# Layer 1's attention: dividing the heads by product sums, and adding its output bias on GpSimd

**Profile.** One profiled execution on the slowest core, in us unless ns is written; L12 is line 12 of the kernel. 1 busy time (PEld: TensorE's weight loads), 2 busy tenths in 40 slices (PEclk: granted clock), 3 DMA queues, 4 the chain that ended last, 5 costly groups with the idle time before them and its releaser, 6 DMA issues. The chain is left out here.

```text
span 1188.8 us, 22954 instructions
## 1 busy us (share of the span) xinstructions
PE 1069.7 (90%) x6913; PEld 764.1 (64%) x6914; DVE 896.4 (75%) x2320; ACT 578.6 (49%) x1268; POOL 699.2 (59%) x979
## 2 busy tenths in 40 slices
PE   7999886888888899999999997999999999999643
PEld 5666574555555678957777766779966666666413
DVE  3999866788898668677788887667667777777395
ACT  2555443555555334455455553235445555554564
POOL 2555553666578764378766778844237677775203
PEclk7999996799889799999999999999999999999755
DMA  7997020000000016500000000025300000000002
GB/s 199 379 398 288 1 82 1 1 2 1 2 19 23 30 57 161 161 16 22 21 22 18 26 19 28 30 68 140 94 8 21 21 19 19 19 8 1 1 0 71
DMA packets 71551, 74.10 MB, mean 62 GB/s; under 512 B 9866, under 2 KB 57492, under 8 KB 71316
## 3 DMA queue, kind: packets, MB, share of 16 engines
q1 hardware_dynamic: 65300, 60.13, 15.8%
q0 software_dynamic: 6144, 12.64, 3.6%
HBM read 26.97 MB, written 45.78 MB: 61 GB/s over the span
## 5 line engine op out<-in xcount | busy, mean ns | idle before, releaser
L783 POOL TENSOR_TENSOR arena<-arena,zinv 128x1024 f32<-128x1024 f32 (+1 forms) x128 | 215.6, 1685 | 106.8 <-DVE zinv L1383 106.0
L1298 DVE TENSOR_REDUCE nmax<-S 128x16 f32<-128x1024 f32 (+1 forms) x128 | 138.8, 1084 | 101.9 <-PE S L2020 98.8
L2020 PEld LDWEIGHTS OX<-arena,pT 128*128 128x128 f32 x1280 | 151.6, 193 | 45.5 <-issue 44.9
L2020 PE MATMUL OX<-arena,pT 128*128 128x128 f32 x1280 | 166.3, 282 | 5.8 <-ACT pT L1072 5.7
L2020 PE MATMUL S<-arena,xT 128*128 128x512 f32 (+1 forms) x320 | 161.1, 602 | 1.1 <-ACT arena L1042 0.8
L1072 ACT ACTIVATE pT<-PT 128x512 f32<-128x512 f32 x224 | 124.6, 596 | 64.8 <-PE PT L2235 64.2
L2235 PE MATMUL PT<-ident,arena 128*128 128x128 f32 x896 | 132.5, 292 | 19.4 <-POOL arena L783 18.7
L2235 PEld LDWEIGHTS PT<-ident,arena 128*128 128x128 f32 x896 | 105.3, 148 | 54.6 <-POOL arena L783 37.9
L1358 DVE TENSOR_REDUCE zsum<-arena 128x16 f32<-128x1024 f32 (+1 forms) x128 | 137.7, 1076 | 0.0
L1349 DVE TENSOR_TENSOR arena<-S,nmax 128x1024 f32<-128x1024 f32 (+1 forms) x128 | 136.0, 1063 | 0.0
L1001 ACT ACTIVATE arena<-arena 128x1024 f32<-128x1024 f32 (+1 forms) x128 | 120.7, 943 | 6.9 <-DVE arena L1349 6.9
(11 more groups left out here) (374 smaller groups left out, 2324.6 us busy)
## 6 DMA issues: line engine op xcount, KB each, us to landing
x_sorted<-q_in SPq DMA_DIRECT2D x37, 387.0 KB, 4.8
y_sorted<-q_in SPq DMA_DIRECT2D x37, 384.0 KB, 4.7
arena<-x_sorted SPq DMA_DIRECT2D x62, 129.0 KB, 2.3
y_sorted<-arena SPq DMA_DIRECT2D x62, 128.0 KB, 2.1
x<-in_x SPq DMA_DIRECT2D x4, 512.0 KB, 7.8
out<-x SPq DMA_DIRECT2D x8, 256.0 KB, 2.3
moe_flat<-y_sorted,pos POOLq DMA_INDIRECT x96, 2.6
moe_flat<-in_L_gate_up_T SPq DMA_DIRECT2D x1, 1280.0 KB, 6.8
```

What stands on the lines that cost most here:

```text
L783: pool.tensor_tensor(pr, pr, z, ALU.mult).then_inc(s.probs_done, 1)
L1298: dve.tensor_reduce(nmax[:, p, 0:H], S[p][:, 0:W].rearrange("p (h k) -> p h k", h=H), AX.X, ALU.max, negate=True).then_inc(s.max_done, 1)
L2020: return pe.matmul(out, lhsT, rhs, start=start, stop=stop)
```

**Old kernel.**

| | us |
|---|---|
| runs | 1184.3, 1190.56, 1193.06 (median 1190.56) |
| the profiled execution, its own time | 1190.58 |
| its span, first to last instruction | 1188.8 |
| outside of the span | 1.8 |
| layer 1's attention, first to last residual (L1307) | 212.08 to 400.96 |

**Reference program.**

```python
x = x + tanh(g_xattn[1]) * L1(layernorm(x), ctx_768)

def L1(x, y):                      # H, D = 16, 8
    q, k, v = (heads(x @ wq + bq), heads(y @ wk + bk), heads(y @ wv + bv))
    scores = einsum('bhqd,bhkd->bhqk', q, k) / sqrt(D)
    attn = softmax(scores, axis=-1)
    out = einsum('bhqk,bhkd->bhqd', attn, v)
    return out.reshape(B, Sq, 128) @ wo + bo
```

**Change tried.** In layer 1 alone, the probabilities are no longer divided before they are turned. `turn` works on the exponentials as they are and waits for ACT's exponential alone. `heads1` is followed by eight more products of the same shape, with a constant `v1_ones` of zeros and ones in the place of the values. They put into `GV[:, P:2P]` the sum of each head's exponentials, once for each of its 8 output rows. DVE takes the reciprocal of those 128 x 128 sums and multiplies the head outputs by it, straight from `GV` to `attnT`, at the start of the next step, ahead of `score_max`. `output1` waits for that. DVE's `zsum` and `zinv`, POOL's L783 and ACT's L1084 fall away in layer 1.

The bias product in `output1` falls away too. POOL scales `bo` by the gate once and adds it to x, one tile of 128 x 128 per step, for tile t+3 in step t, once the tile's normalised rows are made. DVE's residual waits for it.

Semaphores are renamed (`zinv_done` and `attn_evac` into `sums_applied`, `bias0_added` into `bias_added`), and the counts of layers 2 and 3 are shifted by `soft0`; what these layers do is unchanged. The diff, cut to its core:

```diff
         self.small = dh < KEYS
+        self.soft0 = TILES * (l - (l > 1))
...
+        v1_ones = sb("v1_ones", [P, 64])
...  POOL, step
-                    if is_tile(n):
-                        done(pool, s.zinv_done, a.tile0 + n)
+                    if is_tile(n) and not a.small:
+                        done(pool, s.sums_applied, a.tile0 + n)
                         pr = probs[:, (r + 1) % 4, 0:a.H * KEYS].rearrange("p (h k) -> p h k", h=a.H)
...
+                    m = t + 3
+                    if a.l == 1 and is_tile(m):
+                        pool.wait_ge(s.xn_done, a.tile0 + m + 1)
+                        if m == 0:
+                            pool.wait_ge(s.bias_added, BATCHES + 1)
+                        pool.tensor_tensor(x[:, m, :], x[:, m, :], bo_in[:, 1, :], ALU.add).then_inc(s.bias_added, 1)
...  POOL, ahead of layer 1
             pool.memset(v1, 0.0).then_inc(s.v1_zeroed, 1)
+            pool.memset(v1_ones[:, :], 0.0).then_inc(s.v1_zeroed, 1)
+            pool.wait_ge(s.v1_zeroed, 2)
+            for e in range(2):
+                for half in range(2):
+                    pool.memset(v1_ones[64 * e:64 * e + 64, 48 * half + 8 * e:48 * half + 8 * e + 8], 1.0).then_inc(s.v1_zeroed, 1)
+                    pool.wait_ge(s.v1_zeroed, 3 + 2 * e + half)
...
+            pool.wait_ge(s.small_loaded, SMALL)
+            pool.tensor_scalar(bo_in[:, 1, :], bo_in[:, 1, :], tg[:, 1:2], None, ALU.mult).then_inc(s.bias_added, 1)
             pool.wait_ge(s.m_evac, ATTN[2].mn0)
...  ACT, step
-                    if a.small and is_tile(t):
-                        done(act, s.attn_done, t)
-                        done(act, s.out_done, a.tile0 + t - 2)
-                        act.activation(attnT[:, r % 2, :], GV[:, 0:P], ACT.Copy).then_inc(s.attn_evac, 1)
...  DVE, step
+                    if a.small and is_tile(t - 1):
+                        heads = attnT[:, (r + 3) % 2, :]
+                        dve.wait_ge(s.attn_done, t)
+                        done(dve, s.out_done, a.tile0 + t - 3)
+                        dve.reciprocal(heads, GV[:, P:2 * P]).then_inc(s.head_sums_inverted, 1)
+                        dve.wait_ge(s.head_sums_inverted, t)
+                        dve.tensor_tensor(heads, GV[:, 0:P], heads, ALU.mult).then_inc(s.sums_applied, 1)
                     if a.small:
                         score_max()
...
                         if a.small:
+                            dve.wait_ge(s.bias_added, BATCHES + 1 + t)
                             dve.scalar_tensor_tensor(out=xt, in0=GV[:, 0:P], scalar=tg[:, 1:2], in1=xt,
...
-                    if is_tile(n):
+                    if is_tile(n) and not a.small:
                         T, p, j = a.tile0 + n, (r + 1) % 2, (r + 1) % 4
                         dve.wait_ge(s.exp_done, T + 1)
                         dve.tensor_reduce(zsum[:, p, 0:H], probs[:, j, 0:W].rearrange("p (h k) -> p h k", h=H), AX.X,
...
-                    if is_tile(t + 1):
-                        dve.wait_ge(s.sum_done, T + 1)
-                        done(dve, s.probs_done, T - 2)
-                        dve.reciprocal(zinv[:, p, 0:H], zsum[:, p, 0:H]).then_inc(s.zinv_done, 1)
+                    if is_tile(t + 1) and not a.small:
+                        dve.wait_ge(s.sum_done, a.soft0 + t + 2)
+                        done(dve, s.probs_done, a.soft0 + t - 1)
+                        dve.reciprocal(zinv[:, p, 0:H], zsum[:, p, 0:H]).then_inc(s.sums_applied, 1)
...  PE, step
                         out = GV[:, 0:P]
-                        pe.wait_ge(s.attn_evac, t)
-                        mm(out, ones[0:1, :], bo_in[0:1, 1, :], stop=False)
-                        mm(out, attnT[:, (r + 1) % 2, :], wo1, start=False).then_inc(s.out_done, 1)
+                        pe.wait_ge(s.sums_applied, a.tile0 + t)
+                        mm(out, attnT[:, (r + 1) % 2, :], wo1).then_inc(s.out_done, 1)
...
+                        for c in range(8):
+                            rows = slice(32 * (c % 4), 32 * (c % 4) + 32)
+                            at = 32 * (c // 4)
+                            ins = mm(GV[rows, P:2 * P], v1_ones[:, at:at + 32], pT[:, r % 2, P * c:P * c + P],
+                                     start=c < 4, stop=c >= 4)
                         ins.then_inc(s.attn_done, 1)
...
                     def turn(k):
-                        pe.wait_ge(s.probs_done, a.tile0 + t + 1)
+                        if a.small:
+                            pe.wait_ge(s.exp_done, a.tile0 + t + 1)
+                        else:
+                            pe.wait_ge(s.probs_done, a.soft0 + t + 1)
```

More of the change, by code:

```diff
@@ L172, in __init__ @@
         self.attn_done = sem("attn_done")
-        self.attn_evac = sem("attn_evac")
+        self.head_sums_inverted = sem("head_sums_inverted")
         self.kT_done = sem("kT_done")
@@ L194, in __init__ @@
         self.sum_done = sem("sum_done")
-        self.zinv_done = sem("zinv_done")
+        self.sums_applied = sem("sums_applied")
         self.probs_done = sem("probs_done")
@@ L225, in __init__ @@
         self.x0_done = sem("x0_done")
-        self.bias0_added = sem("bias0_added")
+        self.bias_added = sem("bias_added")
         self.router_done = sem("router_done")
@@ L872, in add_bias0 @@
                 xb = x[:, 2 * b:2 * b + 2, :]
-                pool.tensor_tensor(xb, xb, bias0[:, b:b + 1, :].to_broadcast([P, 2, D]), ALU.add).then_inc(s.bias0_added, 1)
+                pool.tensor_tensor(xb, xb, bias0[:, b:b + 1, :].to_broadcast([P, 2, D]), ALU.add).then_inc(s.bias_added, 1)
             for b in range(0, BATCHES, 2):
@@ L1051, in filled @@
                                 act.wait_ge(s.sides_made, 4)
-                                act.wait_ge(s.v1_zeroed, 1)
+                                act.wait_ge(s.v1_zeroed, 6)
                             for e in range(2):
@@ L1730, in add0 @@
                 done(dve, s.down0_done, b)
-                dve.wait_ge(s.bias0_added, b + 1)
+                dve.wait_ge(s.bias_added, b + 1)
                 xb = x[:, 2 * b:2 * b + 2, :].rearrange("p t d -> p (t d)")
```

**Outcome.** Run time went down by 0.8%.

The changed kernel takes 1177.57 us (median of 11 runs, 1174.84 to 1184.38), the kernel before, measured beside it, 1189.4 us (11 runs, 1183.22 to 1193.06). The ratio is 0.992, with an interval of 0.990 to 0.994: faster by 0.8%. The forecast was 1172.5, with a range of 1163 to 1184. So direction and range held, but the gain is 12 us in the medians (12.5 in the two profiled spans) where 18 were forecast. That is within 1% of before, a case to which the prediction had given 0.25.

The account below looks back on a forecast made before the run. Bound: layer 1's two-step loop over GpSimd's multiplication, plus low clock stretches. 148.8 us at full clock plus 5.5 of low stretches, 154.3 against 172.2, is 17.9 less: 1190.6 - 18 = 1172.5 us, range 1163 to 1184.

Parts of the forecast that it names:

- a case to which the prediction had given 0.25: Whole kernel: time within 1% (12 us) of before, made up of dear reciprocal, no effect and the rest; chance 0.25.
- The loop of 5.6 us over GpSimd's multiplication: Layer 1: zinv, GpSimd multiplication, turn, heads, scores, nmax and back to zinv take 11.21 us per two steps.
- VectorE's own sum: Layer 1, VectorE: steps of 5.1 us without routing, 5.45 with it; 148.8 us for 28 steps at full clock.
- the new wait: VectorE, layer 1: with zsum gone, the normalised rows wait about 0.1 us for GpSimd's inverse deviation.
- the reciprocal: VectorE, layer 1: the reciprocal of 128 columns takes 0.85 us, bounds 0.35 and 1.96.
- The rival of a dear reciprocal: VectorE, layer 1: reciprocal of 1.2 to 1.4 us, 10 to 15 us more over 28 steps, 1182 to 1187; chance 0.16.
- GpSimd loses 1.90 per tile and gains the bias. ... Nobody needs it for two steps.: GpSimd, layer 1: the multiplication of 1.90 us per tile goes, a bias addition of 0.4 comes, needed by nobody for two steps.
- the low stretches: TensorE at 1.2 GHz in layer 1: ten stretches fall to five, at 1.1 us each, 5.5 us.
- TensorE's round: TensorE, layer 1: its own round per step is 5.0 us, just under VectorE's 5.1.
- The opening and drain: Start and end of the layer 1 stage: change of 0, within 1.5 us either way.
- The cost of the sums: TensorE, layer 1: eight more products in sixteen passes cost 0.43 us, bounds 0.3 and 0.65.
- The rival that the clock turns the change slower: TensorE, layer 1: pauses in each step bring clock 0.50; with half the steps low 15 us more, 1206; chance 0.06.

Follow-up runs that it names:

- the doubled reciprocal: Changed kernel with the reciprocal of the head sums taken twice on VectorE, the first into a spare tile: 1205.15 us, ratio 1.015 to the kernel before.
- the version with the wait: Changed kernel, but GpSimd in layer 1 waits after the inverse deviation until VectorE has normalised that tile: 1161.5 us, ratio 0.979 to the kernel before.
- the version with the copy ahead: Changed kernel with GpSimd waiting for the normalised rows, plus a superfluous 128x512 GpSimd copy before that wait, tiles 0 to 27: 1167.84 us, ratio 0.982.
- the one with the sums alone: Changed kernel with its bias added by a TensorE product again, GpSimd adding nothing to x: 1176.04 us, ratio 0.990 to the kernel before.

**Why the prediction was right or wrong.**

**Right: what goes.** The loop of 5.6 us over GpSimd's multiplication was the limit, and it went. VectorE waits for scores twice now, for 14 times before, and its round is the limit that takes over (the doubled reciprocal).

**Right: VectorE's own sum.** 148.8 us at full clock were worked out for the 28 steps. With the hold-up taken away, the same kernel has 148.56. Part of that closeness is luck. The 11 steps without routing took 54.3 (56.1 forecast), the 17 with it 94.3 (92.7). Inside a step, by start times of that version: residual to reciprocal 2.63 (2.72 forecast with the new wait, which did not come), reciprocal to multiplication 0.98 (0.95), multiplication 0.21 (0.27), `nmax` to residual 1.13 (1.09). Together that is 4.95 for 5.03.

**A term off, within its mark: the reciprocal.** It took 945 ns, for 850 forecast. Between 16 and 128 columns that is (945 - 245) / 112 = 6.25 ns per column, above the slope of the earlier trace rows and below the 8.3 that the prediction estimated from the Trainium skill ("VectorE: DVE Perf Modes", section "First, the fixed hardware budget"). The wide one reads PSUM and the narrow one SBUF, so the slope may hold some of that. The rival of a dear reciprocal, 1.2 us and more, falls.

**The step that failed: "GpSimd loses 1.90 per tile and gains the bias. ... Nobody needs it for two steps."** GpSimd's instructions were priced by who waits for their results. Nobody does. But they run while VectorE normalises (or routes), and hold it up: 14.5 us over the 28 steps, where nothing was put. The prediction counted the removed multiplication only as room ("over 1.5 us per step more"). It did not ask what GpSimd would do in that room, and when. Its next instructions come directly behind the inverse deviation, which is also what starts the normalisations, so they meet in every step without routing, and in some with it.

**Mis-sized: the low stretches.** The forecast was that they fall from ten to five and cost 5.5 us. In the steady part two were left, around 262 and 293 us. A window row of the changed kernel for one of them, columns as in the earlier trace rows:

```profile
262.00:265.50 3.50, 3.50 (x32) 2.91 (x34) 3.40 (x8) 1.94 (x6) 1.57 (x3) 0.53 0.00 0
```

VectorE stays busy for 3.40 of these 3.50 us, and the step over it takes 5.95 us like its neighbours, so here a slower TensorE costs nothing: its longer work at 1.2 GHz hides in its own wait. That and the smaller number make up the 5.5 us, which partly cover the 14.5. Why the stretches come stays open. In the version with the wait none was low in the 28 steps; with the doubled reciprocal there were nine, the last of them just at the end. TensorE's mean wait at `output1` over 200 to 390 us was 0.63, 0.75 and 1.28 us in the version with the wait, the changed kernel and the one with the doubled reciprocal (19.5 / 31, 23.2 / 31, 34.5 / 27), which looks like a relation. But the version with the copy ahead waits 0.74 us (23.0 / 31) and has none, and the one with the sums alone 0.62 (16.8 / 27) and has two.

**Off in the safe direction.** TensorE's round was put at 5.0 and is at most 4.5. The opening and drain were put at 0 within 1.5 and gave 3.4 and 2.5 less. The cost of the sums, 0.43, is the measured 0.44, and the bias on GpSimd, 0.4, is 0.46. The rival that the clock turns the change slower falls with the granted clock: 0.951 over the span, 0.930 before.

**The account.** The forecast for the steady part was 17.9 us less. The hold-up took 14.5 of that, and 5.7 came back, 5.5 from the low stretches and 0.2 from the full-clock sum: 9.2 are left (the last digit is rounding). Opening and drain add 5.9, the stretch before layer 1's first `nmax` takes 3.3, and the rest of the span gives some 0.8: 12.5 in the spans.

**Luck.** The range held partly by luck. With the hold-up alone added to the forecast, the time would have been 1172.5 + 14.5 = 1187, outside of it. What brought it back were terms that the forecast had mis-sized the other way, the low stretches and the opening and drain.

**What to carry to other kernels.**

When work is removed from GpSimd, ask when its remaining work will run, not only who waits for it: work that moves beside certain of VectorE's operations (here the normalisations from SBUF to SBUF and small ones with two inputs from SBUF) is charged to VectorE's step although no semaphore ties them. It shows as a mean duration that differs between two kernels for one line and one shape (345 against 721 ns), while no wait names GpSimd. If VectorE is the limit, a wait that keeps GpSimd behind those operations can be worth more than the change itself: here 1.3%, for 0.8%.

**What was not expected of the hardware.**

- A normalisation of 128x128 from SBUF to SBUF took 0.34 us alone, 0.74 beside GpSimd's copy of 0.61, and 1.18 beside its product of 1.04, each of which started up to 0.06 us behind it by the records. An operation of 128x8 with two inputs from SBUF took 0.88 for 0.17. The length is GpSimd's remaining time plus little, not a share of it.
- In these cases GpSimd's own duration was unchanged (0.61 and 1.04 us in either position). Where GpSimd's instruction started later behind VectorE's, it was the longer one: in the trace of the changed kernel a sum of one column at 1038.22, 0.20 us behind the start of a normalisation, took 0.38 us for 0.20 in the mean of its line, and the bias at 332.65, 0.12 us behind one, 0.52 for 0.46. These are single rows; no run was made for them.
- Not every operation of VectorE's from SBUF to SBUF was held. The layer-norm statistics take 0.28 us beside GpSimd's product, here in the trace of before (see also 249.21 in the earlier trace rows):

```profile
248.86 1.04 POOL L790 TENSOR_TENSOR arena<-M,half_heads 128x512 f32<-128x512 f32 x1
...
249.41 0.28 DVE L1329 BATCH_NORM_STATS2 stats<-x 128x6 f32<-128x128 f32 x1
```

- The operations that read PSUM were not held: the wide reciprocal took 0.95 us both beside the product of 1.04 and beside an addition.
- Layer 0 shows the same in both kernels: over the first 115 us one of its two normalisations (L1281 before) takes 536 ns in the mean before the change and 528 after, the other 310 both times. At 67.10 us of the trace before, it takes 0.66 beside GpSimd's multiplication of 1.05 from 66.63. What this costs there was not tried.
- TensorE's passes of 32 columns of weights, sixteen at a time on four groups of partitions, take 0.62 us for one batch and 1.06 for two.
